# Gated scan: keys and queries made once and repeated by products with identity columns

## The chip, the cores and the metric

The kernel runs on one core of a Trainium2 chip. The metric is the device time of one execution in microseconds (us); lower is better. TensorE does the matrix products into PSUM, VectorE and ScalarE read PSUM and write SBUF, and each engine works through its own instruction stream and waits on semaphores for the others.

## What is computed

The program is a chain of twelve layers on an input of 2 x 1024 tokens of 128 features, each after a normalisation and with a residual. The change lies in one of them, the gated scan of layer 0 (16 heads of 8 features):

```python
q = (x @ Wq).reshape(b, s, H, HD)
k = (x @ Wk).reshape(b, s, H, HD)
v = (x @ Wv).reshape(b, s, H, HD)
fg = jax.nn.sigmoid(x @ Wf + bf).reshape(b, s, H, HD)
def step(state, inp):
    qt, kt, vt, gt = inp
    state = state * gt[..., None] + vt[..., None] * kt[..., None, :]
    out_t = jnp.einsum('bhij,bhj->bhi', state, qt)
    return (state, out_t)
```

The state of a head is an 8 x 8 matrix: row i follows value feature i, column j key feature j.

## The kernel before

The stage "scan" lies between the normalisation "ln0b", which leaves the normalised input turned in `xnT` (features on partitions, 2048 tokens along the free dimension), and the normalisation "mix0_norm" of its result `mixed`. A partition stands for one value feature (h, i); the scan over 1024 tokens runs along the free dimension, once for each key feature j of 0 to 7 and each of the two batch entries: 16 steps.

For step j each partition (h, i) needs the key feature (h, j), so each key feature must stand on the 8 partitions of its head. Before, a first block makes repeated weights for this: VectorE copies every eighth column of Wk and Wq eight times over (L601, 16 copies, into `krep_w` and `qrep_w`), and each step multiplies the whole input by them in float32. A second block, `scan_over_tokens`, then loops over the two batch entries:

- TensorE (L633, all raw and repeated products) makes values into `p_k[0]` and gates into `p_q`. Then, for each j, it makes repeated keys j+1 into one of two `p_k` banks and repeated queries j+1 into the only `p_q`, which it may write when step j's second multiply has read it, and then sums step j's products over j into `p_out` by matmuls with the identity (L666).
- ScalarE copies values to `vT` (L675), makes gates `gT` by a sigmoid (L677), and at the end copies `p_out` to `mixed` (L679). All of this belongs to one batch entry; the next one starts its values when the former has ended.
- VectorE does three instructions a step on 128 x 1024: `vk` = values x keys (L690, the first multiply), the scan `state` (L692), `sq` = state x queries (L700, the second multiply, into one of two buffers).

A float32 product of 512 columns is two TensorE instructions in the profile, so one of 1024 columns is four. Each stage ends with its semaphores cleared and a barrier of all engines. `G.loaded` counts the weights, fetched during the layer before ("ffn0a"). `E.W1T` and `E.W2T` are float32 tiles for a later layer (L777, L778), not written before its stage.

## Time and profile before

| | us |
|---|---|
| median of 3 runs (2415.73 to 2423.8) | 2417.51 |
| profiled execution, its own time | 2417.18 |
| its span, first to last instruction | 2415.5 |
| TensorE busy over the span | 2028.3 |
| VectorE busy over the span | 1601.8 |
| the scan's TensorE products begin | 76.33 |
| its last second multiply begins | 173.00 |

The spans of busy time say little on a chain of stages with different limits; the stretch of the scan, from 73 to 178 us, is to be read by itself. Times in the rows below are counted from the span's start.

### The profile page before, as it was taken

What the parts mean: (1) busy time and instruction counts of PE and PEld (TensorE: products, weight loads), DVE (VectorE), ACT (ScalarE), POOL (GpSimd) and SP (SyncE); (2) the same over time, 40 slices, a digit from 0 to 9 for tenths busy, and PEclk for the clock granted to TensorE, in tenths of its full rate; (3) what the DMA queues carried; (4) which work ended last, traced back from release to release, by engine and by line L of the source; (5) the groups of instructions that cost most, each with busy time, mean ns of one, the idle gap of its engine ahead of it and who ended that gap; (6) DMA issues with size and microseconds to landing.
All of it is one profiled execution on the core that took longest, in us unless ns stands there. A gap on an engine that the chain in (4) does not pass through costs nothing. (4 is left out here: it accounts for less than half of the span.)

```text
span 2415.5 us, 38870 instructions
## 1 busy us (share of the span) xinstructions
PE 2028.3 (84%) x13805; PEld 1328.1 (55%) x13805; DVE 1601.8 (66%) x3156; ACT 1299.8 (54%) x2475; POOL 486.0 (20%) x512
## 2 busy tenths in 40 slices
PE   5785473899999974679999999999999975994898
PEld 3454371333333324566666666666666664883788
DVE  6775445888888832557777777777777756457545
ACT  4113242377777762457666666666666643442443
POOL 2001333222122213442222222222222121002000
PEclk8897685799999995789999999999999986997899
DMA  8000023011011001100000000000000030000000
GB/s 181 0 0 1 25 62 123 21 38 29 28 28 33 24 3 46 41 17 3 5 5 7 5 5 5 8 5 5 5 8 5 1 123 1 1 1 1 1 1 19
DMA packets 74056, 55.69 MB, mean 23 GB/s; under 512 B 23663, under 2 KB 65583, under 8 KB 73743
## 3 DMA queue, kind: packets, MB, share of 16 engines
q1 hardware_dynamic: 71374, 48.11, 7.3%
q0 software_dynamic: 2496, 5.13, 0.7%
q8 instruction: 113, 1.85, 0.3%
q14 instruction: 73, 0.60, 0.1%
HBM read 37.97 MB, written 13.93 MB: 21 GB/s over the span
## 5 line engine op out<-in xcount | busy, mean ns | idle before, releaser
L1926 DVE CUSTOM_DVE_ANT_0 mix_h_weights<-mix_h_p_s,mix_h_bias 128x1024 f32<-128x1024 f32 x256 | 312.7, 1222 | 231.0 <-PE mix_h_p_s L1763 179.7
L1459 ACT ACTIVATE mix_a_e<-mix_a_p_e 128x512 f32<-128x512 f32 (+3 forms) x768 | 328.1, 499 | 124.3 <-PE mix_a_p_e L1411 118.6
L1875 ACT ACTIVATE mix_h_weights<-mix_h_weights,mix_h_neg_max 128x1024 f32<-128x1024 f32 x256 | 294.7, 1151 | 89.4 <-DVE mix_h_neg_max L1926 88.9
L1763 PE MATMUL mix_h_p_s<-mix_h_k,mix_h_q 128*128 128x512 f32 x1024 | 332.6, 446 | 2.9 <-POOL mix_h_k L1713 2.9
L1487 DVE TENSOR_REDUCE mix_a_part_max<-mix_a_p_s 128x2 f32<-128x1024 f32 (+1 forms) x256 | 282.5, 1152 | 24.6 <-PE mix_a_p_s L1387 16.1
L1774 PE MATMUL mix_h_p_t<-ident,mix_h_weights 128*128 128x128 f32 x2048 | 265.4, 272 | 0.0
L1763 PEld LDWEIGHTS mix_h_p_s<-mix_h_k,mix_h_q 128*128 128x128 f32 x1024 | 180.4, 189 | 152.8 <-issue 129.2
L1774 PEld LDWEIGHTS mix_h_p_t<-ident,mix_h_weights 128*128 128x128 f32 x2048 | 239.0, 141 | 35.5 <-issue 0.8
L1791 PE MATMUL mix_h_p_y<-mix_h_turned,mix_h_V 128*64 128x512 f32 x1024 | 247.7, 605 | 0.0
L1867 ACT COPY mix_h_turned<-mix_h_p_t 128x512 f32<-128x512 f32 x256 | 149.7, 585 | 169.9 <-PE mix_h_p_t L1774 168.3
L1411 PE MATMUL mix_a_p_e<-mix_qs,mix_ks 50*128 50x512 bf16 (+3 forms) x768 | 186.1, 331 | 15.4 <-ACT mix_a_e L1459 10.7
L1705 POOL TENSOR_SCALAR mix_h_bias<-dist 128x1920 f32<-128x1920 f32 x32 | 161.5, 5046 | 112.8 <-DVE mix_h_neg_max L1926 107.5
L1387 PE MATMUL mix_a_p_s<-mix_ks,mix_qs 48*128 48x512 bf16 (+3 forms) x768 | 144.7, 346 | 42.2 <-PEq L54 20.4
L1935 DVE COPY mix_h_turned<-mix_h_p_t 128x512 f32<-128x512 f32 x256 | 175.5, 686 | 2.0 <-PE mix_h_p_t L1774 2.0
L1425 PE MATMUL mix_a_p_y<-mix_a_e,mix_V 128*9 128x512 f32 (+3 forms) x1536 | 161.6, 493 | 4.9 <-ACT mix_a_y L1465 1.8
L1344 POOL TENSOR_SCALAR_AFFINE_SELECT mix_a_e<-mix_a_e 128x512 f32<-128x512 f32 x128 | 81.2, 634 | 367.7 <-ACT mix_a_e L1459 367.7
L1713 POOL CAST mix_h_k<-mix_h_k 64x512 fp32r<-64x512 f32 x64 | 39.0, 609 | 526.9 <-ACT mix_h_k L1853 526.7
L1411 PEld LDWEIGHTS mix_a_p_e<-mix_qs,mix_ks 50*128 50x128 bf16 x768 | 54.7, 94 | 138.7 <-ACT mix_a_e L1459 128.7
L1791 PEld LDWEIGHTS mix_h_p_y<-mix_h_turned,mix_h_V 128*64 128x64 f32 x1024 | 62.2, 136 | 94.8 <-issue 94.7
L1387 PEld LDWEIGHTS mix_a_p_s<-mix_ks,mix_qs 48*128 48x128 bf16 x768 | 42.4, 95 | 123.4 <-DVE mix_a_part_max L1487 59.2
L1484 DVE TENSOR_REDUCE mix_a_part_max<-mix_a_p_s 128x4 f32<-128x512 f32 (+1 forms) x64 | 61.0, 959 | 28.6 <-PE mix_a_p_s L1393 28.1
L1393 PE MATMUL mix_a_p_s<-mix_masks,mix_halves 64*128 64x128 bf16 x1024 | 79.3, 226 | 0.0
(573 smaller groups left out, 3585.8 us busy)
## 6 DMA issues: line engine op xcount, KB each, us to landing
ffn_raw<-in_L_ffn_W_dram SPq DMA_DIRECT2D x8, 512.0 KB, 7.4
mix_qs<-mix_q SPq DMA_DIRECT2D x32, 96.0 KB
mix_ks<-mix_k SPq DMA_DIRECT2D x32, 96.0 KB
mix_qs<-mix_q SPq DMA_DIRECT2D x32, 64.0 KB
mix_ks<-mix_k SPq DMA_DIRECT2D x32, 64.0 KB
ffn_wo<-in_L_attn_Wo_dram SPq DMA_DIRECT2D x64, 32.0 KB, 1.9
ffn_wg<-in_L_ffn_Wg_dram SPq DMA_DIRECT2D x4, 512.0 KB, 6.8
ffn_wu<-in_L_ffn_Wu_dram SPq DMA_DIRECT2D x4, 512.0 KB, 6.8
```

The source lines that it names most:

```text
L1387: mm = pe.matmul(slot[:, i, at:at + w], q[rows, n, j, g * P:(g + 1) * P], k_[rows, n, j, c * CH:c * CH + w], start=True, stop=False, skip_ ...
L1411: pe.matmul(p_e[at % 3][:, 0:w], k_[rows, n, j // 2, kt * P:(kt + 1) * P], q[rows, n, j // 2, q0:q0 + w], start=True, stop=True).then_inc( ...
L1425: mm = pe.matmul(p_y[32 * j:32 * j + VW, q0 - qc * CH:q0 - qc * CH + w], V[m // QUADS][:, unit + j, kt, :], e[:, (m * NG + n) % 3, j, 0:w] ...
L1459: act.activation(e[:, (m * NG + n) % 3, j % 2 * 2 + j // 2, 0:w], p_e[at % 3][:, 0:w], ACT.Exp).then_inc(e_done, 1)
L1487: ins = dve.tensor_reduce(part_max[:, :, pair, at], slot[:, :, 0:w], AX, ALU.max, negate=True)
L1705: pool.tensor_scalar(bias[u % 2][:, :], dist[:, :], float(np.float32(2.0 ** (-8.0 / (AH - u % AH)))), None, ALU.mult).then_inc(bias_ready, 1)
L1763: mm = pe.matmul(slot[:, keys], q1[u % 2][:, queries], k[u % 2][:, keys], start=(part == 0), stop=stop, skip_group_check=True)
L1774: mm = pe.transpose(p_t[j // TPC][:, j % TPC * P:(j % TPC + 1) * P], weights[g % 3][:, j * P:(j + 1) * P], C.ident[:, :])
L1791: mm = pe.matmul(p_y[half * AD:(half + 1) * AD, :], V[u // HC % 2][:, u % HC, j, :], turned[c][:, j, :], start=(pair == 0), stop=(pair == ...
L1875: act.activation(weights[g % 3][:, :], weights[g % 3][:, :], ACT.Exp, bias=neg_max[:, g % 4:g % 4 + 1], scale=-1.0, accum_out=sums[u % 2][ ...
L1926: dve.tensor_tensor_reduce(weights[g % 3][:, :], p_s[t % 2][:, :], bias[u % 2][:, at:at + SEQ], 1.0, 3.0e38, ALU.add, ALU.min, neg_max[:, ...
L1935: dve.tensor_copy(turned[t // TPC][:, TPC:TPB, at:at + P], p_t[1][:, :].rearrange("p (t a) -> p t a", a=P)).then_inc(t_second, 1)
```

## The change

The first block and the repeated weights are dropped. Keys and queries are now made once for each batch entry by a float32 product ("raw"), and split into two float32r parts: ScalarE copies the product to a high part, VectorE subtracts it from the product to get the low part. For each step the keys (and queries) are repeated by products of both parts with `pick[:, j, :]`, identity columns in float32r, four matmuls of 512 columns (`repeat`).

The loop over batch entries becomes one straight run of 16 steps. TensorE's order at the start is raw keys, raw values, raw gates, repeated keys 0, raw queries, repeated queries 0; VectorE makes the low part of the queries behind the scan of step 0. The four raw products of the second batch entry are put behind steps 2 to 5 (`EXTRA`), in the same two `p_k` banks that hold the repeated keys, and VectorE makes their low parts behind steps 5 and 6. `vT`, `gT` and the parts have one buffer for each batch entry; `vk`, `state` and `sq` move into the expert tiles `E.W1T`.

```diff
-            krep_w = S.sb("krep_w", [P, HD, D])
-            qrep_w = S.sb("qrep_w", [P, HD, D])
-            with nc.Block() as block:
-                @block.vector
-                def _(dve):
-                    dve.wait_ge(G.loaded, 16 * 9)
-                    for j in range(HD):
-                        for rep, w in ((krep_w, W["Wk"]), (qrep_w, W["Wq"])):
-                            dve.tensor_copy(rep[:, j, :].rearrange("p (h i) -> p h i", i=HD),
-                                            w[:, j:D:HD].unsqueeze(2).to_broadcast([P, H, HD]))
-            scan_over_tokens(nc, C, S, W, bf, krep_w, qrep_w, xnT, mixed)
+            scan_over_tokens(nc, C, S, G, E, W, bf, xnT, mixed)
...
+    STEPS_OF = BATCH * HD
+    EXTRA = {2: "v", 3: "f", 4: "k", 5: "q"}
+    pick = S.sb("pick", [P, HD, D], F32R)
+    vT = [S.sb(f"vT{b}", [P, SEQ]) for b in range(BATCH)]
+    gT = [S.sb(f"gT{b}", [P, SEQ]) for b in range(BATCH)]
+    kT = [[S.sb(f"kT{b}_{part}", [P, SEQ], F32R) for part in ("high", "low")] for b in range(BATCH)]
+    qT = [[S.sb(f"qT{b}_{part}", [P, SEQ], F32R) for part in ("high", "low")] for b in range(BATCH)]
+    scratch = ([E.W1T[:, e:e + 2, :].rearrange("p e f -> p (e f)") for e in range(0, NEXP, 2)]
+               + [E.W2T[:, e:e + 2, :, :].rearrange("p e m d -> p (e m d)") for e in range(0, NEXP, 2)])
+    sq, state = scratch[0:2], scratch[2]
+    vk = scratch[3]
...
+    uses = [("k", 0), ("v", 0)]
+    for s in range(STEPS_OF):
+        uses.append(("K", s))
+        if s - 1 in EXTRA:
+            uses.append((EXTRA[s - 1], 1))
+    USE = {entry: k for k, entry in enumerate(uses)}
+    RAW = [("k", 0), ("v", 0), ("f", 0), ("q", 0)] + [(EXTRA[s], 1) for s in sorted(EXTRA)]
+    def bank_of(entry):
+        return {("f", 0): p_q, ("q", 0): p_out}[entry] if entry not in USE else p_k[USE[entry] % 2]
...
         @block.tensor
         def _(pe):
+            def free_bank(entry):
+                if USE[entry] >= 2:
+                    what, n = uses[USE[entry] - 2]
+                    if what == "K":
+                        wait(pe, vk_done, n + 1)
...
+            def raw(entry):
+                if entry in USE:
+                    free_bank(entry)
+                what, b = entry
+                for c in range(SEQ // CH):
+                    mm = pe.matmul(bank_of(entry)[:, c * CH:(c + 1) * CH], W["W" + what][:, :],
+                                   xnT[:, b * SEQ + c * CH:b * SEQ + (c + 1) * CH], start=True, stop=True)
+                mm.then_inc(raw_ready, 1)
+            def repeat(dst, j, parts):
+                for c in range(SEQ // CH):
+                    for x in range(2):
+                        mm = pe.matmul(dst[:, c * CH:(c + 1) * CH], pick[:, j, :], parts[x][:, c * CH:(c + 1) * CH],
+                                       start=(x == 0), stop=(x == 1))
+                return mm
+            def k_of(s):
+                b, j = s // HD, s % HD
+                free_bank(("K", s))
+                wait(pe, low_done, 2 * b + 1)
+                repeat(p_k[USE["K", s] % 2], j, kT[b]).then_inc(k_ready, 1)
+            def q_of(s):
+                b, j = s // HD, s % HD
+                wait(pe, g_stored, 1)
+                wait(pe, low_done, 2 * b + 2)
+                wait(pe, sq_done, s)
+                repeat(p_q, j, qT[b]).then_inc(q_ready, 1)
+            pe.wait_ge(G.loaded, 16 * 9)
+            for entry in RAW[:3]:
+                raw(entry)
+            pe.wait_ge(pick_ready, 1)
+            k_of(0)
+            raw(RAW[3])
+            q_of(0)
+            for s in range(STEPS_OF):
+                b, j = s // HD, s % HD
+                if s + 1 < STEPS_OF:
+                    k_of(s + 1)
+                    q_of(s + 1)
+                if s in EXTRA:
+                    raw((EXTRA[s], 1))
+                if j == 0:
+                    wait(pe, out_stored, b)
+                wait(pe, sq_done, s + 1)
+                for t in range(TPB):
+                    mm = pe.matmul(p_out[:, t * D:(t + 1) * D], sq[s % 2][:, t * P:(t + 1) * P], C.ident[:, :],
+                                   start=(j == 0 and t % TPC == 0), stop=(j == HD - 1), skip_group_check=True)
+                mm.then_inc(summed, 1)
         @block.scalar
         def _(act):
+            def store(entry):
+                what, b = entry
+                p = bank_of(entry)
+                wait(act, raw_ready, RAW.index(entry) + 1)
+                if what == "v":
+                    act.copy(vT[b][:, :], p[:, :]).then_inc(v_stored, 1)
+                elif what == "f":
+                    act.activation(gT[b][:, :], p[:, :], ACT.Sigmoid, bias=bf[:, 0:1]).then_inc(g_stored, 1)
+                else:
+                    act.copy((kT if what == "k" else qT)[b][0][:, :], p[:, :]).then_inc(high_done, 1)
+            for entry in RAW:
+                store(entry)
+            for b in range(BATCH):
+                wait(act, summed, (b + 1) * HD)
+                act.copy(mixed[:, b * TPB:(b + 1) * TPB, :], p_out[:, :].rearrange("p (t d) -> p t d", d=D)
                          ).then_inc(out_stored, 1)
         @block.vector
         def _(dve):
+            def low(what, b):
+                parts = (kT if what == "k" else qT)[b]
+                wait(dve, high_done, 2 * b + (2 if what == "q" else 1))
+                dve.tensor_tensor(parts[1][:, :], bank_of((what, b))[:, :], parts[0][:, :].bitcast(F32), ALU.subtract
+                                  ).then_inc(low_done, 1)
+            for j in range(HD):
+                ins = dve.tensor_copy(pick[:, j, :].rearrange("p (h i) -> p h i", i=HD),
+                                      C.ident[:, j:D:HD].unsqueeze(2).to_broadcast([P, H, HD]))
+            ins.then_inc(pick_ready, 1)
+            low("k", 0)
+            for s in range(STEPS_OF):
+                b = s // HD
+                wait(dve, v_stored, b + 1)
+                wait(dve, g_stored, b + 1)
+                wait(dve, k_ready, s + 1)
+                dve.tensor_tensor(vk, vT[b][:, :], p_k[USE["K", s] % 2][:, :], ALU.mult).then_inc(vk_done, 1)
+                wait(dve, vk_done, s + 1)
+                dve.tensor_tensor_scan(state, gT[b][:, :], vk, 0.0, ALU.mult, ALU.add).then_inc(scanned, 1)
+                if s == 0:
+                    low("q", 0)
+                wait(dve, scanned, s + 1)
+                wait(dve, q_ready, s + 1)
+                wait(dve, summed, s - 1)
+                dve.tensor_tensor(sq[s % 2], state, p_q[:, :], ALU.mult).then_inc(sq_done, 1)
+                if s - 1 in EXTRA and EXTRA[s - 1] in "kq":
+                    low(EXTRA[s - 1], 1)
```

## Rows read from the trace of the kernel before

**Rows 1.** The page's first line.
```profile
span 2415.5 us, 38870 instructions
```
**Rows 2.** Windows: length, busy us of PE, PEld, DVE, ACT, POOL, PEclk, DMA, GB/s.
```profile
80.00:130.00 50.00, 47.20 (x204) 28.15 (x202) 37.77 (x24) 6.21 (x6) 0.00 (x0) 1.00 0.00 0
130.00:179.00 49.00, 43.12 (x193) 26.32 (x192) 38.53 (x28) 3.73 (x4) 0.00 (x0) 0.99 0.00 0
```
**Rows 3.** Groups of lines by shape, 73 to 178 us: busy, mean ns, idle before.
```profile
L690 DVE TENSOR_TENSOR scan_vk<-scan_vT,scan_p_k 128x1024 f32<-128x1024 f32 x16 | 19.5, 1220 | 21.9 <-ACT scan_gT L677 16.0 <-PE scan_p_k L633 5.9
```
**Rows 4.** Timeline of a middle step: start, duration, engine, line; idle before in brackets.
```profile
98.87 1.88 PE L633 MATMUL scan_p_q<-xnT,scan_qrep_w 128*128 x4
100.59 1.95 PE L666 MATMUL scan_p_out<-ident,scan_sq 128*128 128x128 f32 x16
102.37 1.88 PE L633 MATMUL scan_p_k<-xnT,scan_krep_w 128*128 x4
...
104.29 1.22 DVE L690 TENSOR_TENSOR scan_vk<-scan_vT,scan_p_k 128x1024 f32<-128x1024 f32 x1 [0.42 <-PE scan_p_k L633]
```
**Rows 5.** Timeline of VectorE, steps 0 and 1, without waits.
```profile
87.05 1.22 DVE L700 TENSOR_TENSOR scan_sq<-scan_state,scan_p_q 128x1024 f32<-128x1024 f32 x1
88.19 1.21 DVE L690 TENSOR_TENSOR scan_vk<-scan_vT,scan_p_k 128x1024 f32<-128x1024 f32 x1
89.44 2.29 DVE L692 TENSOR_TENSOR_SCAN scan_state<-scan_gT,scan_vk 128x1024 f32<-128x1024 f32 x1
91.76 1.22 DVE L700 TENSOR_TENSOR scan_sq<-scan_state,scan_p_q 128x1024 f32<-128x1024 f32 x1
```
**Rows 6.** Timeline of all engines: start of the scan, batch boundary, last step.
```profile
73.43 0.23 DVE L601 COPY scan_krep_w<-ffn_Wk 128x128 f32<-128x128 f32 x1 [2.57 <-PEq L54]
...
76.33 3.45 PE L633 MATMUL scan_p_k<-xnT,ffn_Wv 128*128 x4 [4.29 <-PEq L594]
...
79.62 1.88 PE L633 MATMUL scan_p_q<-xnT,ffn_Wf 128*128 x4
...
80.85 1.28 ACT L677 ACT_TABLE_LOAD   x1
...
82.14 1.11 ACT L677 ACTIVATE scan_gT<-scan_p_q,ffn_bf 128x1024 f32<-128x1024 f32 x1
...
83.47 1.22 DVE L690 TENSOR_TENSOR scan_vk<-scan_vT,scan_p_k 128x1024 f32<-128x1024 f32 x1 [7.78 <-ACT scan_gT L677]
...
123.53 1.22 DVE L700 TENSOR_TENSOR scan_sq<-scan_state,scan_p_q 128x1024 f32<-128x1024 f32 x1
...
132.95 1.22 DVE L690 TENSOR_TENSOR scan_vk<-scan_vT,scan_p_k 128x1024 f32<-128x1024 f32 x1 [8.20 <-ACT scan_gT L677]
...
173.00 1.22 DVE L700 TENSOR_TENSOR scan_sq<-scan_state,scan_p_q 128x1024 f32<-128x1024 f32 x1
```
**Rows 7.** Timeline of ffn0b: float32r matmuls (three lie between) and subtractions.
```profile
240.07 0.39 PE L362 MATMUL ffn0b_p_up<-ffn0b_xT_low,ffn_up 128*128 128x512 f32 x1
...
241.01 0.39 PE L362 MATMUL ffn0b_p_up<-ffn0b_xT_low,ffn_up 128*128 128x512 f32 x1
241.18 2.50 DVE L427 TENSOR_TENSOR ffn0b_hidden_low<-ffn0b_whole,ffn0b_hidden_high 128x512 fp32r<-128x512 f32 x4 [0.23 <-ACT ffn0b_hidden_high L404]
```
**Rows 8.** Timeline of TensorE and windows, ffn0a and ffn0b: gaps and granted clock.
```profile
54.91 0.47 PE L381 MATMUL ffn0a_p_down<-ffn0a_hidden_high,ffn_down 128*128 128x512 f32 x1 [1.70 <-DVE ffn0a_hidden_low L427]
...
56.86 0.63 PE L381 MATMUL ffn0a_p_down<-ffn0a_hidden_low,ffn_down 128*128 128x512 f32 x1
...
57.29 0.63 PE L381 MATMUL ffn0a_p_down<-ffn0a_hidden_high,ffn_down 128*128 128x512 f32 x1
...
246.61 0.47 PE L381 MATMUL ffn0b_p_down<-ffn0b_hidden_high,ffn_down 128*128 128x512 f32 x1 [1.70 <-DVE ffn0b_hidden_low L427]
...
55.00:58.80 3.80, 3.80 (x12) 2.86 (x12) 1.98 (x4) 0.39 (x1) 0.00 (x0) 0.56 0.64 144
242.00:250.00 8.00, 5.77 (x24) 3.37 (x24) 6.34 (x11) 5.09 (x10) 0.00 (x0) 1.00 0.00 0
```

More of the change, by code:

```diff
@@ L629, in _ @@
         def _(pe):
-            with pe.Fori(0, BATCH) as b:
-                def product(dst, w):
-                    for c in range(SEQ // CH):
-                        mm = pe.matmul(dst[:, c * CH:(c + 1) * CH], w, xnT[:, ds(b * SEQ + c * CH, CH)],
-                                       start=True, stop=True)
-                    return mm
-                def k_of(j):
-                    if j == 0:
-                        pe.wait_ge(v_stored, b + 1)
-                    else:
-                        pe.wait_ge(vk_done, b * HD + j - 1)
-                    product(p_k[j % 2], krep_w[:, j, :]).then_inc(k_ready, 1)
-                def q_of(j):
-                    if j == 0:
-                        pe.wait_ge(g_stored, b + 1)
-                    else:
-                        pe.wait_ge(sq_done, b * HD + j)
-                    product(p_q, qrep_w[:, j, :]).then_inc(q_ready, 1)
-                pe.wait_ge(sq_done, b * HD)
-                product(p_k[0], W["Wv"][:, :]).then_inc(v_ready, 1)
-                product(p_q, W["Wf"][:, :]).then_inc(f_ready, 1)
-                k_of(0)
-                q_of(0)
-                for j in range(HD):
-                    if j + 1 < HD:
-                        k_of(j + 1)
-                        q_of(j + 1)
-                    if j == 0:
-                        pe.wait_ge(out_stored, b)
-                    pe.wait_ge(sq_done, b * HD + j + 1)
-                    for t in range(TPB):
-                        mm = pe.matmul(p_out[:, t * D:(t + 1) * D], sq[j % 2][:, t * P:(t + 1) * P], C.ident[:, :],
-                                       start=(j == 0 and t % TPC == 0), stop=(j == HD - 1), skip_group_check=True)
-                    mm.then_inc(summed, 1)
@@ new lines, in free_bank @@
+            def free_bank(entry):
[3 more added lines that the diff above has]
+                        wait(pe, vk_done, n + 1)
+                    elif what == "v":
+                        wait(pe, v_stored, n + 1)
+                    elif what == "f":
+                        wait(pe, g_stored, n + 1)
+                    else:
+                        wait(pe, low_done, 2 * n + (2 if what == "q" else 1))
+            def raw(entry):
[6 more added lines that the diff above has]
+                mm.then_inc(raw_ready, 1)
@@ L670, in _ @@
         @block.scalar
         def _(act):
-            with act.Fori(0, BATCH) as b:
-                act.wait_ge(vk_done, b * HD)
-                act.wait_ge(v_ready, b + 1)
-                act.copy(vT[:, :], p_k[0][:, :]).then_inc(v_stored, 1)
-                act.wait_ge(f_ready, b + 1)
-                act.activation(gT[:, :], p_q[:, :], ACT.Sigmoid, bias=bf[:, 0:1]).then_inc(g_stored, 1)
-                act.wait_ge(summed, (b + 1) * HD)
-                act.copy(mixed[:, ds(b * TPB, TPB), :], p_out[:, :].rearrange("p (t d) -> p t d", d=D)
+            def store(entry):
[4 more added lines that the diff above has]
+                    act.copy(vT[b][:, :], p[:, :]).then_inc(v_stored, 1)
+                elif what == "f":
+                    act.activation(gT[b][:, :], p[:, :], ACT.Sigmoid, bias=bf[:, 0:1]).then_inc(g_stored, 1)
+                else:
+                    act.copy((kT if what == "k" else qT)[b][0][:, :], p[:, :]).then_inc(high_done, 1)
@@ L683, in _ @@
         def _(dve):
-            with dve.Fori(0, BATCH) as b:
-                chain = Chain(dve, own, b * HD * 2)
-                dve.wait_ge(v_stored, b + 1)
-                dve.wait_ge(g_stored, b + 1)
-                for j in range(HD):
-                    dve.wait_ge(k_ready, b * HD + j + 1)
-                    dve.tensor_tensor(vk[:, :], vT[:, :], p_k[j % 2][:, :], ALU.mult).then_inc(vk_done, 1)
-                    dve.wait_ge(vk_done, b * HD + j + 1)
-                    dve.tensor_tensor_scan(state[:, :], gT[:, :], vk[:, :], 0.0, ALU.mult, ALU.add).then_inc(own, 1)
-                    dve.wait_ge(own, b * HD + j + 1)
-                    dve.wait_ge(q_ready, b * HD + j + 1)
-                    if j >= 2:
-                        dve.wait_ge(summed, b * HD + j - 1)
-                    else:
-                        dve.wait_ge(summed, b * HD)
-                    dve.tensor_tensor(sq[j % 2][:, :], state[:, :], p_q[:, :], ALU.mult).then_inc(sq_done, 1)
+            def low(what, b):
[3 more added lines that the diff above has]
+                                  ).then_inc(low_done, 1)
```

23 lines of the change are left out of this document (7 added, 16 removed).

## The prediction

> **What bounds the kernel now.** I read the page first, for the span of 2415.5 us on one core [rows 1]. The code puts every stage into a block that ends with a barrier of all engines, so the changed stage is a stretch with its own limit, and what it gains reaches the end whole. The windows by stage show the stretch: from 80 to 179 us TensorE is busy 47.2 of 50 and 43.1 of 49 us at granted clock 1.00 and 0.99 (2.4 GHz), and no DMA runs [rows 2]. The waits put a number on VectorE's loss: its multiply by the keys (L690) stood idle 21.9 us, 16.0 of them for the sigmoid at the two batch starts and 5.9 for the key products [rows 3].
>
> The timeline of a middle step shows why. The query products start at 98.87, the sums at 100.59, the next key products at 102.37: 1.72 us for a product of 1024 columns, 1.78 for the sums. With keys and queries a step costs TensorE 1.72 + 1.72 + 1.78 = 5.22 us, and L690 at 104.29 has waited 0.42 us for its keys [rows 4]. Where VectorE did not wait, at steps 0 and 1, its spacings are 1.25 (multiply to scan), 2.32 (scan to second multiply) and 1.14 (to the next multiply): 4.71 us a step [rows 5]. So TensorE sets the step, VectorE is 0.51 behind, and at the batch boundary the scan stands from 123.53 (last L700) to 132.95 [rows 6].
>
> **Cost of the new pieces.** *Repeat.* Four float32r matmuls of 512 columns. The nearest rows, in ffn0b, are spaced (241.01 - 240.07) / 4 = 0.235 us [rows 7]; I take 0.93 for a repeat, plus 0.20 from the last start's end to VectorE, as now (key products 102.37 + 1.72 + 0.20 = 104.29, where L690 starts [rows 4]). At 1.2 GHz such matmuls are 0.43 apart (57.29 - 56.86) [rows 8], a repeat 1.72. The step then costs TensorE 0.93 + 0.93 + 1.78 = 3.64, below VectorE's 4.71: VectorE becomes the bound. By the Trainium skill, "TensorE: Matmul & The Clock Gate", section "Back-to-back issue gap", a stream of 512-column matmuls sustains about 131 ns each, a repeat about 0.52; these rows show 0.235, and I sum by them.
>
> *Low part* (L690's shape: PSUM and SBUF in, but float32r out). No row shows it; the bounds are L690's spacing, 1.14 to 1.25 [rows 5], and ffn0b's float32r subtraction from SBUF, 2.50 / 4 = 0.63 for half the columns, 1.25 for all [rows 7]. I take 1.14. Four of them; two lie inside the first steps, two between steps 5 and 7.
>
> *Selection columns.* Eight VectorE copies instead of sixteen (the first at 73.43 [rows 6]), under the raw products, which TensorE needs until past 80; free. *Block removed*: TensorE starts near 73.5 instead of 76.33, since VectorE's first copy in that place is at 73.43 [rows 6]. *Loops made straight*: at the boundary of the old loop no gap shows beside the waits; nothing. *Scratch in the expert tiles*: same type and memory, and DMA share is 0.00 there [rows 2]; nothing.
>
> **The start, in order.** Raw k, v and f are 12 instructions, 5.16 us at full clock. Before, four at 1.2 GHz took 76.33 to 79.62 and the clock then rose [rows 6], about 3 us into the work. If it rises 3 us in, the products end at 73.5 + 3.0 + (5.16 - 1.5) = 80.2; if 6 us in, at 81.7. The key copy, key low part and value copy lie beside them. Then ScalarE has the table load (80.85 to 82.13 now, directly ahead of the sigmoid at 82.14 [rows 6]) and the sigmoid of 1.11; multiply 0 follows 0.22 later, as now (83.47). That is 82.3 to 83.1, or 83.5 if v is late as well; I take 82.8, 0.7 sooner than before. This leans on a table load that costs 1.28 and no more. The Trainium skill, "ScalarE: Activation LUTs", section "What ACT_TABLE_LOAD costs", adds a drain and comes to about 2.66 us, which would put all after it up to 1.4 later (2410.7); the row shows 0.01 us between load and sigmoid, so I leave it out.
>
> Now the change's own new wait. The raw queries run behind the first repeated keys, and VectorE makes their low part after scan 0: it starts 3.57 after multiply 0 (1.25 + 2.32) and ends 1.22 later, at 82.8 + 4.79 = 87.6. TensorE's first repeated queries wait for it, and behind that wait stand the keys of step 1 and the sums of step 0; on VectorE the second multiply of step 0 waits. TensorE has by then had nothing to do since the raw queries ended near 83.5, about 4 us. A gap of 1.70 us in ffn0a was followed by the half clock (the row at 54.91, then 0.56 in 55 to 58.8), an equal one in ffn0b (246.61) was not [rows 8]. Four us is well past both, so I expect 1.2 GHz here. Repeated queries 87.65 to 89.37, keys of step 1 to 91.1, multiply 1 at 91.3. (At 2.4 GHz: second multiply at 88.78, multiply 1 at 89.9.) Before it was at 88.19 [rows 5]: the change is 3.1 us behind at this point.
>
> **Steps 1 to 15.** Fifteen starts, 14 intervals of 4.71 = 65.9. Added to that, in steps 2 to 5 the raw products of batch 1 raise TensorE's work to 3.64 + 1.72 = 5.36. I follow both engines from multiply 2 (time 0). Its step's second multiply ends at 4.79, and TensorE then has queries 3, raw v, sums 2 and keys 4: these are ready at 4.79 + 0.06 + 0.93 + 1.72 + 1.78 + 0.93 + 0.20 = 10.41. Multiply 4 starts there instead of at 9.42, multiply 5 at 15.77. Multiply 6 would come at 15.77 + 4.71 = 20.48 (its keys are ready at 21.13), but has the key low part ahead of it: 20.48 + 1.14 = 21.62. Raw queries wait on TensorE for that low part, 0.1 us or so, and sums 5 and keys 7 behind them have over 1 us in hand. Multiply 7 comes 4.71 + 1.14 later at 27.47, multiply 8 at 32.18. Six plain steps are 28.26: the preparation of batch 1 costs 3.92, of it 2.28 low parts and 1.64 TensorE. ScalarE's copies and sigmoid lie beside. The 9.4 us of the old boundary are gone.
>
> So the last second multiply ends at 91.3 + 65.9 + 3.9 + (1.25 + 2.32 + 1.22) = 165.9, against 173.00 + 1.22 = 174.2 before [rows 6]: 8.3 sooner. Sums, copy and norm behind it stay. Only, TensorE idles about 2 us before the last sums, where it idled 1.4; should the clock fall there they take up to 1.8 longer; I put 0.4. Sum: -7.9 us. The profiled execution took 2417.18 (its span and 1.7 around it), 0.3 under the median of the runs. Forecast 2417.2 - 7.9 = 2409.3.
>
> **The rivals.** *A, the clock holds through the gap.* For: 1.70 idle in ffn0b cost nothing [rows 8]. Then multiply 1 is at 89.9, 1.4 more won: 2407.9. Chance 0.14.
>
> *B, the clock keeps falling in the steps (slower).* TensorE now idles 1.07 of every 4.71 us. At 1.2 GHz a step is 2 x 3.64 = 7.28, 2.57 over the VectorE step. Three steps at the low clock eat the gain (7.9 / 2.57), six make it 0.3% slower; half of the 15, say 8, give 2409.3 + 20.6 = 2429.9. For: the fall after 1.70 us. Against: from 242 to 250 TensorE was busy 5.77 of 8 us, less than 3.64 of 4.71, and kept 1.00 [rows 8]; and a TensorE at half clock would have no idle time in these steps. Chance 0.06.
>
> *C, the repeats are no cheaper* (it doesn't do what it says: 0.43 an instruction at full clock). The step stays 5.22: multiply 1 at 91.3, 14 x 5.22 = 73.1, four raw products 6.9 between them, 4.8 to the end: 176.1, 1.9 later: 2419.1. Against: the ffn0b rows have the same shapes and types [rows 7]. Chance 0.05.
>
> *D, the skill's rate of 131 ns.* TensorE would then not show in steps 2 to 5 (1.64 less), and repeated queries and keys at the start would be shorter by some 0.4 each: about 2407. The measured 0.235 speaks against it. Chance 0.03.
>
> **How the numbers follow.** The forecast has 0.72. Its bounds: start 0.5 sooner to 0.7 later; the low clock at the start 0 to 3 us; last sums 0 to 1.8; a low part up to 0.1 more each; these give 2407 to 2414. With A and D, and with runs of before that lie 8 us apart (2415.7 to 2423.8), the range is 2404 to 2414. B and C are left out of it. A measurement of this kernel tells about 0.3% (7.25 us) from no change, so faster means below 2410.3, and the forecast lies close to that line: of its 0.72 I give 0.41 to the faster side, 0.31 to the same. With A and D faster is 0.58, same with C 0.36, slower (B) 0.06.
>
> **What the changed profile would show.** Four float32r matmuls about 0.235 apart in each repeat; multiplies 4.71 apart in steps 8 to 15, with no wait for TensorE; some 3.9 us extra between multiplies 2 and 8; no gap between batches; first multiply near 82.8; second multiply of step 0 late by its wait for queries, with the granted clock at 0.5 around 87 to 92; last second multiply ending near 166. I am wrong if the multiplies still wait for TensorE in the plain steps, if the granted clock is at half for several of them, or if the first multiply is later than 84.

## The result and the profile after

| us | before | after |
|---|---|---|
| median of the timed runs, 22 of each | 2424.10 (2415.63 to 2427.09) | 2413.55 (2405.51 to 2418.37) |
| profiled execution, its own time | 2417.18 | 2417.55 |
| its span | 2415.5 | 2415.8 |
| first statistics of ln0b to those of mix0_norm | 116.1 | 108.1 |

The ratio after to before is 0.9964 [0.9954, 0.9975], which is -8.7 us on 2424.10 (-11.2 to -6.1); the medians lie 10.55 us apart. Against the 2417.51 that was shown ahead of the prediction the change gives only -3.96, where -8.2 was forecast, and the two profiled executions differ by 0.4. So there are two things to read: what the changed stage does, and why the totals don't show it.

**The changed stage.** The page after, first lines:

```profile
span 2415.8 us, 38868 instructions
...
PE 2020.5 (84%) x13821; PEld 1336.9 (55%) x13821; DVE 1604.9 (66%) x3152; ACT 1300.4 (54%) x2476; POOL 486.1 (20%) x512
```

TensorE is busy 7.8 us less than before (2028.3), VectorE 3.1 more (1601.8). The statistics of the norms (line L145), two groups of before and then the same two of after; the numbers behind the count are ns of one, then the first and last start:

```profile
L145 DVE BATCH_NORM_STATS2 ln0b_stats<-X x16: 260/276/294, 62.1 to 65.7; 128x6 f32<-128x128 f32 x16
...
L145 DVE BATCH_NORM_STATS2 mix_norm_stats<-mix_mixed x16: 262/277/294, 178.2 to 181.8; 128x6 f32<-128x128 f32 x16
```

```profile
L145 DVE BATCH_NORM_STATS2 ln0b_stats<-X x16: 261/279/296, 61.3 to 64.8; 128x6 f32<-128x128 f32 x16
...
L145 DVE BATCH_NORM_STATS2 mix_norm_stats<-mix_mixed x16: 261/276/295, 169.4 to 172.9; 128x6 f32<-128x128 f32 x16
```

They mark the stage off: 178.2 - 62.1 = 116.1 before, 169.4 - 61.3 = 108.1 after, 8.0 less. It also began 0.8 sooner after, which no edit explains; times below are compared from the stage's start where that matters. VectorE's groups by line and shape after, 72 to 168 us (the view of [rows 3]):

```profile
L736 DVE TENSOR_TENSOR moe_W1T<-scan_vT,scan_p_k 128x1024 f32<-128x1024 f32 x16 | 19.5, 1216 | 6.2 <-ACT scan_gT L707 4.0 <-PE scan_p_k L659 2.2
...
L723 DVE TENSOR_TENSOR scan_kT_low<-scan_p_k,scan_kT_high 128x1024 fp32r<-128x1024 f32 x2 | 2.4, 1220 | 3.7 <-ACT scan_kT_high L709 3.7
```

The first multiply now waits 6.2 us instead of 21.9: the sigmoid once (4.0) instead of twice, the keys 2.2 instead of 5.9. A low part takes 1.22 us, as the multiply does. The timeline after has the start, the steps that carry batch 1, a plain step and the end (the views of [rows 4 to 6]):

```profile
80.18 1.28 ACT L707 ACT_TABLE_LOAD   x1
...
81.48 1.11 ACT L707 ACTIVATE scan_gT<-scan_p_q,ffn_bf 128x1024 f32<-128x1024 f32 x1
...
82.69 1.22 DVE L736 TENSOR_TENSOR moe_W1T<-scan_vT,scan_p_k 128x1024 f32<-128x1024 f32 x1 [4.02 <-ACT scan_gT L707]
...
86.15 1.20 DVE L723 TENSOR_TENSOR scan_qT_low<-scan_p_out,scan_qT_high 128x1024 fp32r<-128x1024 f32 x1
...
87.50 0.47 PE L659 MATMUL scan_p_q<-scan_qT_high,scan_pick 128*128 128x512 f32 x1 [4.03 <-DVE scan_qT_low L723]
...
88.78 1.22 DVE L744 TENSOR_TENSOR moe_W1T<-moe_W1T,scan_p_q 128x1024 f32<-128x1024 f32 x1 [1.43 <-PE scan_p_q L659]
88.86 0.63 PE L659 MATMUL scan_p_k<-scan_kT_low,scan_pick 128*128 128x512 f32 x1
89.29 0.63 PE L659 MATMUL scan_p_k<-scan_kT_high,scan_pick 128*128 128x512 f32 x1
...
90.48 1.22 DVE L736 TENSOR_TENSOR moe_W1T<-scan_vT,scan_p_k 128x1024 f32<-128x1024 f32 x1 [0.48 <-PE scan_p_k L659]
...
95.97 0.40 PE L659 MATMUL scan_p_q<-scan_qT_high,scan_pick 128*128 128x512 f32 x1
96.20 0.40 PE L659 MATMUL scan_p_q<-scan_qT_low,scan_pick 128*128 128x512 f32 x1
...
105.87 1.22 DVE L736 TENSOR_TENSOR moe_W1T<-scan_vT,scan_p_k 128x1024 f32<-128x1024 f32 x1 [1.16 <-PE scan_p_k L659]
...
127.64 1.22 DVE L736 TENSOR_TENSOR moe_W1T<-scan_vT,scan_p_k 128x1024 f32<-128x1024 f32 x1
...
132.36 1.21 DVE L736 TENSOR_TENSOR moe_W1T<-scan_vT,scan_p_k 128x1024 f32<-128x1024 f32 x1
...
164.21 1.22 DVE L744 TENSOR_TENSOR moe_W1T<-moe_W1T,scan_p_q 128x1024 f32<-128x1024 f32 x1
...
165.49 2.05 PE L694 MATMUL scan_p_out<-ident,moe_W1T 128*128 128x128 f32 x16 [1.67 <-DVE moe_W1T L744]
```

Float32r matmuls start 0.23 us apart at full clock. Multiply 8 to 9 (127.64 to 132.36) takes 4.72 without a wait. The loss sits at the start: TensorE stood 4.03 us for the low part of the queries, and multiply 1 came 7.79 after multiply 0, where it took 4.72 before. Windows after, columns as in [rows 2]:

```profile
72.00:80.00 8.00, 7.39 (x11) 3.26 (x12) 2.40 (x9) 1.86 (x2) 0.00 (x0) 0.60 0.00 0
...
86.00:93.00 7.00, 5.50 (x22) 4.29 (x23) 5.06 (x5) 0.00 (x0) 0.00 (x0) 0.76 0.00 0
130.00:170.00 40.00, 29.97 (x192) 24.98 (x190) 35.55 (x27) 2.03 (x2) 0.00 (x0) 1.00 0.00 0
...
354.60:899.30 544.70, 456.74 (x4328) 167.88 (x4328) 408.85 (x560) 360.13 (x833) 117.87 (x179) 0.91 0.12 36
```

Within the steps the granted clock falls to 1.2 GHz once, in 86 to 93, and it stays at 2.4 GHz in the plain steps with TensorE busy 29.97 of 40 us.

**The totals.** The last window is the stacked attention (first statistics of ln1b to those of ln1c), whose code the change doesn't touch. Before it was:

```profile
361.70:901.10 539.40, 452.60 (x4328) 166.66 (x4328) 408.87 (x560) 359.96 (x833) 117.86 (x179) 0.91 0.12 36
```

The same 4328 matmuls took TensorE 456.74 us instead of 452.60, while VectorE and ScalarE agree within 0.2 us, and the stage took 544.7 instead of 539.4. Together with the stages between (+1.7) and behind (+2.1), less the 0.8 ahead, this hides the 8.0 us in the profiled pair (0.3 in the span). The other runs show how common that is. Sorted by time, the 22 of each kernel leave a widest gap (2419.16 to 2422.61 before, 2412.54 to 2414.55 after) that I use to part them. The parting is made after the fact and is rough: 17 runs of before timed beside experiments 9 and 10 leave no such gap.

| | shorter runs: number, mean | longer runs: number, mean |
|---|---|---|
| before | 7, 2417.13 | 15, 2424.96 |
| after | 11, 2409.13 (mean granted clock 0.9129) | 11, 2417.03 (0.9083) |
| after - before | -8.0 | -7.9 |

Like with like the change gives the 8 us that the stage shows; the traces of experiments 1 to 15 test this in another way below. Before, too, the shorter runs have the higher clock: of 19 runs timed beside the first experiments, 11 average 2417.67 at 0.9139 and 8 average 2425.69 at 0.9101. The profiled execution of before and two of the three shown runs were of the shorter kind, 15 of its 22 are of the longer, and the profiled one of after is of the longer.

### The profile page after: what moved, and what is told of

Same layout as the page of the kernel before. It is cut to its first block and busy times, and to the rows that moved or that the text cites. A ratio compares the mean times of both kernels' runs of the same rounds, so it can differ in the third digit from the quotient of the medians.

```text
span 2415.8 us, 38868 instructions
## 1 busy us (share of the span) xinstructions
PE 2020.5 (84%) x13821; PEld 1336.9 (55%) x13821; DVE 1604.9 (66%) x3152; ACT 1300.4 (54%) x2476; POOL 486.1 (20%) x512
```

## Experiments

**1. Repeats in float32.**

```diff
...
-                    for x in range(2):
-                        mm = pe.matmul(dst[:, c * CH:(c + 1) * CH], pick[:, j, :], parts[x][:, c * CH:(c + 1) * CH],
-                                       start=(x == 0), stop=(x == 1))
+                    mm = pe.matmul(dst[:, c * CH:(c + 1) * CH], pick[:, j, :], parts[0][:, c * CH:(c + 1) * CH],
+                                   start=True, stop=True)
...
```

The identity columns and the stored keys and queries are float32 here; the low parts are still subtracted, but not multiplied.

> The changed kernel with one thing undone: the repeats are float32 products of one part (identity columns and the stored keys and queries in float32; the low parts are still subtracted, but not multiplied). Measure: scan stage, from the first statistics of ln0b to the first of mix0_norm (116.1 us before, 108.1 after). Theory: the gain needs TensorE to fall behind VectorE in a step. A repeat then costs 4 x 0.43 = 1.72 again, a step 5.22 on TensorE, and the four raw products come on top: 14 x 5.22 + 4 x 1.72 = 80.0 from multiply 1 to multiply 15 instead of 70.15, and about 1 us more at the start: stage 119, multiplies waiting for TensorE in every step, 5.22 apart in steps 9 to 15. Rival (the gain is the batch boundary alone, the rate of the repeats is hidden): stage stays 108 to 109, multiplies 4.71 apart.

Ratio 1.0028 [1.0015, 1.0041]; stage 121.0, where 119 was expected. Its group of the first multiply, 72 to 180 us, and a plain step from its timeline:

```profile
L735 DVE TENSOR_TENSOR moe_W1T<-scan_vT,scan_p_k 128x1024 f32<-128x1024 f32 x16 | 19.5, 1222 | 16.6 <-PE scan_p_k L658 12.5 <-ACT scan_gT L706 4.1
```

```profile
151.17 1.88 PE L658 MATMUL scan_p_k<-scan_kT_high,scan_pick 128*128 128x512 f32 x4
152.89 1.88 PE L658 MATMUL scan_p_q<-scan_qT_high,scan_pick 128*128 128x512 f32 x4
153.19 1.22 DVE L735 TENSOR_TENSOR moe_W1T<-scan_vT,scan_p_k 128x1024 f32<-128x1024 f32 x1 [0.52 <-PE scan_p_k L658]
154.61 1.95 PE L693 MATMUL scan_p_out<-ident,moe_W1T 128*128 128x128 f32 x16
```

Each repeat is 1.72 again (152.89 - 151.17), the steps 5.22 to 5.32, and the keys are waited for 12.5 us. Multiply 1 to 15 took 80.46, against 70.15 after and 81.24 before. The cheap repeat is needed; overlapping the batches without it brings 0.8 us, as the raw products then cost TensorE nearly what the boundary did, and the late queries make the first interval 10.31 instead of 4.72, which turns the whole into a loss of 4.9 in the stage.

**2. No overlap of the batches.**

```diff
...
-                if s in EXTRA:
-                    raw((EXTRA[s], 1))
...
+                if s + 1 == HD:
+                    for e in sorted(EXTRA):
+                        raw((EXTRA[e], 1))
+                    k_of(s + 1)
+                    q_of(s + 1)
...
```

> The changed kernel with one thing undone: the raw products of the second batch entry come only after the sums of step 7, with their low parts, so that the second entry starts as the old loop did. Theory: steps are 4.71 throughout with no wait between multiplies 2 and 7; at the boundary sums, four raw products, the two low parts and repeated keys 8 stand in a row, multiply 8 comes about 15.9 us after multiply 7 (4.71 in a plain step). Multiply 1 to 15: 13 x 4.71 + 15.9 = 77.1 instead of 70.15, stage about 115.1, 1 us under before: the float32r repeats alone are nearly eaten by two more raw products at each start. Rival (the repeats bring the gain, the overlap little): stage at most 110.

Ratio 0.9993 [0.9978, 1.0008]; stage 112.9. Its boundary on VectorE:

```profile
116.42 1.22 DVE L739 TENSOR_TENSOR moe_W1T<-scan_vT,scan_p_k 128x1024 f32<-128x1024 f32 x1
...
129.55 1.23 DVE L726 TENSOR_TENSOR scan_kT_low<-scan_p_k,scan_kT_high 128x1024 fp32r<-128x1024 f32 x1 [8.34 <-ACT scan_kT_high L712]
...
132.41 1.21 DVE L739 TENSOR_TENSOR moe_W1T<-scan_vT,scan_p_k 128x1024 f32<-128x1024 f32 x1
```

The interval at the boundary is 15.99 (before 13.00), multiply 1 to 15 takes 77.26. The stage is shorter than expected because its clock had already risen at 71.4 and its first multiply came at 79.79. So the gain is of both parts together: from multiply 1 to 15 the repeats alone give 81.24 - 77.26 = 4.0, the overlap alone 0.8 (experiment 1), and both 11.1.

**3. Raw queries first**, and their low part ahead of step 0.

```diff
-    RAW = [("k", 0), ("v", 0), ("f", 0), ("q", 0)]
+    RAW = [("k", 0), ("q", 0), ("f", 0), ("v", 0)]
...
             low("k", 0)
+            low("q", 0)
...
-                if s == 0:
-                    low("q", 0)
...
```

> The changed kernel with the start reordered: raw keys, raw queries, raw gates, raw values, and the low part of the queries made before multiply 0, where VectorE stands idle 4.0 us in the changed kernel. Theory: multiply 0 about 1 us later (behind the fourth raw product), but its step then has no wait for queries: multiply 1 comes 4.71 after multiply 0 instead of 7.79. Stage 106 to 107 (lower end if the granted clock stays at 1.00 over the about 3 us that TensorE idles before queries 1). Rival (the cost at the start is the number of raw products, not the wait for the low part): stage 108 to 109.

One run, 2408.15; stage 107.1. Two windows and two multiplies:

```profile
86.00:90.00 4.00, 1.26 (x3) 1.10 (x4) 3.93 (x4) 0.00 (x0) 0.00 (x0) 0.85 0.00 0
90.00:93.00 3.00, 3.00 (x17) 2.81 (x17) 2.97 (x2) 0.00 (x0) 0.00 (x0) 0.64 0.00 0
```

```profile
83.79 1.22 DVE L736 TENSOR_TENSOR moe_W1T<-scan_vT,scan_p_k 128x1024 f32<-128x1024 f32 x1 [2.21 <-ACT scan_vT L704]
...
94.37 1.22 DVE L736 TENSOR_TENSOR moe_W1T<-scan_vT,scan_p_k 128x1024 f32<-128x1024 f32 x1 [1.06 <-PE scan_p_k L659]
```

The first interval is 4.73 instead of 7.79, so the late queries do cost 3.1. Of that only 1 us reached the stage, by the first trace of after: the values, now last, put the first multiply 1.0 later within it (83.79 - 61.4 = 22.4, against 82.69 - 61.3 = 21.4), and the clock, after TensorE had been idle for 3.27, fell in the steps behind and cost another 1.1.

**4. The gap filled** with repeats that nobody needs.

```diff
             raw(RAW[3])
+            wait(pe, v_stored, 1)
+            for n in range(4):
+                repeat(p_k[1], 1, kT[0])
             q_of(0)
```

> The changed kernel with four more repeats of keys 1 (written over by the real ones) put between the raw queries and repeated queries 0, where TensorE stood idle for 4.03 us. Nothing else moves. Theory: the idle time made the granted clock fall (0.76 in 86 to 93 us of the changed kernel's trace). Filled, the clock stays at 1.00 there, keys 1 take 0.93 instead of 1.7, and multiply 1 comes 7.1 to 7.2 after multiply 0 instead of 7.79; multiplies 1 to 15 unchanged at 70.15. Rival (the fall came from somewhere else, or costs nothing): 7.8 again.

One run, 2413.60; stage 105.6. Its windows, and multiplies 0 and 1:

```profile
86.00:93.00 7.00, 5.61 (x32) 4.37 (x31) 6.93 (x5) 0.00 (x0) 0.00 (x0) 1.00 0.01 2
...
123.00:132.00 9.00, 7.51 (x40) 7.03 (x41) 7.79 (x7) 1.02 (x1) 0.00 (x0) 0.81 0.01 2
```

```profile
79.89 1.22 DVE L739 TENSOR_TENSOR moe_W1T<-scan_vT,scan_p_k 128x1024 f32<-128x1024 f32 x1 [2.98 <-ACT scan_gT L710]
...
87.11 1.21 DVE L739 TENSOR_TENSOR moe_W1T<-scan_vT,scan_p_k 128x1024 f32<-128x1024 f32 x1
```

With the gap filled the clock holds in 86 to 93 and the first interval is 7.22 instead of 7.79, so the fall costs 0.57 against this trace of after and, as experiments 11 to 15 show, 1.2 to 1.3 against the others. In the six traces that keep this order with the gap open (the four of after, experiments 2 and 9) the clock fell there each time, and in the one with the gap filled it did not: the gap does cause the fall. But the clock fell later, at 125.6 to 129.0 in plain steps, and one step became 5.86. (The stage is shorter than that of after mainly because its clock had risen at 71.0: the first multiply came 18.4 us into it, not 21.4.)

**5. Before, once more.**

> The kernel before, unchanged, for a second trace. Its runs lie in two groups, 2415.6 to 2419.2 and 2422.6 to 2427.1 us; the profiled one was of the lower. Theory: the scan stage is the same (116 us), and where the total differs it differs in later stages, above all the stacked attention (539.4 us in the first trace of before, 544.7 in that of after), with the granted clock. Rival (the change made the later stage slower): the stacked attention stays at 539 to 540 here.

2417.56; stage 116.6, stacked attention 540.0. Multiplies 1 to 15 took 81.24, to the hundredth as in the first trace. The stacked attention came out as the rival had it, but with a total of the shorter kind it doesn't tell the two apart; experiments 11 to 15 take that up.

**6. Queries first, and batch 1 spread in halves** over steps 0 to 6.

```diff
...
+    HALVES = {0: ("k", 0, 2), 1: ("q", 0, 1), 2: ("q", 1, 2), 3: ("f", 0, 1), 4: ("f", 1, 2), 5: ("v", 0, 1), 6: ("v", 1, 2)}
...
                     k_of(s + 1)
+                    if s == 0:
+                        raw(("k", 1))
                     q_of(s + 1)
+                if s and s in HALVES:
+                    raw((HALVES[s][0], 1), *HALVES[s][1:])
...
```

> Start as in the run with the queries first, and the second batch entry's raw products spread: raw keys whole into TensorE's idle time before queries 1, the other three as halves, one half a step in steps 1 to 6. A half adds 0.86, so a step needs 3.64 + 0.86 = 4.50 of TensorE, under VectorE's 4.71. Theory: no wait of the multiplies for keys after multiply 1; multiply 1 to 15 is 14 x 4.71 + 2 low parts of 1.14 = 68.2 instead of 70.15, multiply 1 at 4.7 after multiply 0, no fall of the clock at 88: stage 104 against 108.1 (116.1 before). Rival (halves collide with the single key bank): 70 or more.

One run, 2410.79; stage 105.9, where 104 was expected. Multiply 1 to 15 took 69.89, against 68.2 expected and 70.15 after. But one low part of batch 1 now lies ahead of multiply 1, so the fairer count is from multiply 0: 75.75, against 77.94 after. The clock fell at 93.2, and the step under it took 6.71; with the second half of a raw product behind the repeated queries the next step took 5.10.

**7. The same with batch 1's low parts on GpSimd**, from a float32 copy in SBUF.

```diff
...
+                pool.tensor_tensor(parts[1][:, :], whole[what], parts[0][:, :].bitcast(F32), ALU.subtract).then_inc(low_done, 1)
...
-                if s in (0, 3):
-                    low("k" if s == 0 else "q", 1)
...
```

> The same, with the two low parts of the second batch entry taken from VectorE: ScalarE copies the raw product a second time in float32, and GpSimd subtracts. Theory: VectorE has only its three instructions left in the steps; multiply 1 to 15 is 14 x 4.71 = 65.9, stage about 102, 14 us under before: total ratio to before about 0.994. Rival (GpSimd's two subtractions slow VectorE while they run): the intervals in which they run are longer than 4.71 by more than 1.14 in sum 2.3, and nothing is won against the run before.

Ratio 0.9959 [0.9946, 0.9972]; stage 103.6, where 102 was expected. Its timeline:

```profile
86.44 2.36 POOL L732 TENSOR_TENSOR scan_kT_low<-moe_W2T,scan_kT_high 128x1024 fp32r<-128x1024 f32 x1 [18.40 <-ACT moe_W2T L716]
86.94 4.01 DVE L755 TENSOR_TENSOR_SCAN moe_W1T<-scan_gT,moe_W1T 128x1024 f32<-128x1024 f32 x1
...
102.34 2.38 POOL L732 TENSOR_TENSOR scan_qT_low<-moe_W2T,scan_qT_high 128x1024 fp32r<-128x1024 f32 x1 [13.53 <-ACT moe_W2T L716]
...
102.53 1.22 DVE L759 TENSOR_TENSOR moe_W1T<-moe_W1T,scan_p_q 128x1024 f32<-128x1024 f32 x1
103.67 1.21 DVE L753 TENSOR_TENSOR moe_W1T<-scan_vT,scan_p_k 128x1024 f32<-128x1024 f32 x1
```

The scan under the first subtraction took 4.01 instead of 2.29, more than the 1.14 that a low part costs on VectorE. It ended at 90.95, 2.15 after the subtraction, so nearly its own length later, as if it had waited; one pair of instructions, on an engine whose spans are rough, only suggests this. The second lay over the two multiplies, which read one operand from PSUM, and they kept 1.22 and 1.21. The Trainium skill, "Advanced Engine Details and Errata", section "GPSIMD Details", says that GpSimd shares a read and a write interface with VectorE and that they conflict where VectorE reads two inputs from SBUF; this trace agrees, with 1.72 us lost by the scan, both of whose inputs lie in SBUF. Multiply 0 to 15 took 75.33, against 75.75 in experiment 6, each with one fall of the clock: 0.4 by this move instead of the 2.3 of two low parts. The rest of the shorter stage is the start, where the clock had risen earlier.

**8. and 9. TensorE kept busy in the normalisation ahead** by matmuls that nobody needs: on top of experiment 7, and on the kernel after alone.

```diff
...
+                    def keep_busy(columns):
+                        if warm:
+                            pe.matmul(idle[:, 0:columns], C.ident[:, :], C.dist[:, 0:columns], start=True, stop=True)
+                    for n in range(4):
+                        keep_busy(CH)
                     for g in range(tiles // TPC):
...
                         mm.then_inc(turned_ok, 1)
+                        keep_busy(CH // 2 if g + 1 < tiles // TPC else CH)
...
```

> The same, with float32 products that nobody reads put on TensorE in the normalisation ahead (ln0b), before, between and after its transposes, so that the granted clock is up when the scan begins. In the run without overlap the clock had happened to rise before the scan, and multiply 0 stood 2.9 us sooner than in the changed kernel. Theory: four raw products at 2.4 GHz, multiply 0 about 3 us sooner than in the run before (near 80.8 on the same start of the stage), stage 99. Rival (the clock does not rise in ln0b, whose transposes are short and spread): multiply 0 within 0.5 us of the run before.

> The changed kernel unaltered in the scan, with only the unread float32 products put on TensorE in ln0b. Theory: what moves the start of the scan from run to run is the granted clock at its first products: multiply 0 came 11.3 us after the block's first VectorE copy started when the clock rose 5 us into it (changed kernel: 10.1 after 72.61) and 7.2 after it when the clock was up before. With the clock held up: multiply 0 between 7.0 and 7.6 us after the first VectorE copy of the block (10.1 in the changed kernel), stage about 105, the rest as in the changed kernel (multiply 1 to 15 70.15, 1.1 more if the clock falls once in the steps). Rival (the late first multiply belongs to the order of the products): 10 again.

On top of 7: ratio 0.9952 [0.9934, 0.9970], stage 103.7, where 99 was expected. The clock was up from 38.6, but in experiment 7 it had risen at 71.4 by itself, so the two starts are alike (first multiply 19.3 and 19.6 us into the stage). Alone: ratio 0.9966 [0.9952, 0.9980], stage 106.3, first multiply 80.33 - 62.0 = 18.3 us into it instead of 21.4; the clock still fell after the gap at the start (at 85.9; first interval 7.98), and one fall at 126.9 cost 1.15. A warm start is worth 0 to 3.1 us, by when the clock would have risen anyhow; the totals don't resolve it.

**10. Halves in the gap between repeated keys and queries**, with the order of 3, the busy TensorE of 8, and all on VectorE.

```diff
...
                     k_of(s + 1)
+                    if s in HALVES:
+                        raw((HALVES[s][0], 1), *HALVES[s][1:])
                     q_of(s + 1)
...
-                if s in EXTRA:
-                    raw((EXTRA[s], 1))
...
```

> Queries first, unread products in ln0b, low parts on VectorE, and the halves of the raw products put between repeated keys and repeated queries, where TensorE stands and waits for VectorE, instead of behind the repeated queries (there every second step took 5.10). Theory: the halves vanish in the idle time: intervals of 4.71 and two of 5.86 (low parts), multiply 1 to 15 67.1 to 67.2, multiply 0 near 7.7 to 8.2 us after the block's first copy; stage 102 with the clock held, 103 if it falls once. Ratio to before 0.994. Rival (halves delay the queries as much as the keys): 5.1 remains.

Median 2408.95, ratio 0.9946 [0.9929, 0.9963]; stage 101.8. Its group of the first multiply, 72 to 168 us; the window of the scan; and a step with half a raw product:

```profile
L744 DVE TENSOR_TENSOR moe_W1T<-scan_vT,scan_p_k 128x1024 f32<-128x1024 f32 x16 | 19.4, 1214 | 2.2 <-ACT scan_vT L712 2.2
```

```profile
71.00:166.00 95.00, 78.00 (x425) 58.53 (x424) 82.81 (x79) 12.79 (x13) 0.20 (x1) 1.00 0.00 1
```

```profile
106.46 0.40 PE L667 MATMUL scan_p_k<-scan_kT_low,scan_pick 128*128 128x512 f32 x1
106.70 1.02 PE L659 MATMUL scan_p_k<-xnT,ffn_Wf 128*128 128x512 f32 x2
107.47 1.22 DVE L744 TENSOR_TENSOR moe_W1T<-scan_vT,scan_p_k 128x1024 f32<-128x1024 f32 x1
107.70 0.47 PE L667 MATMUL scan_p_q<-scan_qT_high,scan_pick 128*128 128x512 f32 x1
```

The multiplies wait for no key any more. Half a raw product (0.86) fits between repeated keys and repeated queries, which have time until the scan ends, and it keeps TensorE busy there. Multiply 1 to 15 took 66.96; counted from multiply 0, as one low part lies ahead of multiply 1, it is 72.81, 5.1 less than after, and the clock held from 71.0 to 166.3. This is the best version: it beats both kernels by the stage (101.8 against 108.1 and 116.1), though its ratio's interval still overlaps that of after.

**11. to 15. Both kernels again, without an edit**, to see which level the unchanged stages take.

> The changed kernel again, for a second trace. Theory: plain steps 4.71, multiply 1 to 15 70.15 (71.3 if the clock falls once in the steps); the first multiply where the clock lets it (7 to 11 us after the first copy of the block); total in 2405.5 to 2418.4, the upper group if the stacked attention takes 544.7 or more, the lower if it takes about 540.

> The kernel before, unchanged, third trace. Theory (either kernel draws one of two lengths for the stacked attention): over four new traces, two of each kernel, at least one of before shows about 545 us there and a total over 2422, or one of after shows about 540 and a total under 2410. Rival (the change sets it): before stays at 539 to 540, after at 544.7.

> The changed kernel, unchanged, third trace. Theory: stacked attention 540 or 545 and a total that differs by as much (2405 to 2410, or 2413 to 2418); scan stage 107 to 108.5 in either case, or 105 to 106 if the clock happens to be up at its start. Rival: 544.7 again.

> As the third trace of before: about 545 us in the stacked attention with a total over 2422, or 540 with a total under 2420; scan stage 116 to 117.

> As the third trace of after: 540 with a total under 2410, or 545 with a total of 2413 to 2418; scan stage 107 to 108.5, or 105 to 106 with an early clock.

| us | time | stage of the scan | multiply 0 to 1 | multiply 1 to 15 | stacked attention |
|---|---|---|---|---|---|
| after_again | 2413.40 | 107.4 | 8.45 | 70.14 | 544.7 |
| before_third | 2416.49 | 116.1 | 4.72 | 81.24 | 540.2 |
| after_third | 2415.91 | 107.5 | 8.51 | 70.15 | 544.6 |
| before_fourth | 2419.60 | 116.8 | 4.72 | 81.24 | 541.2 |
| after_fourth | 2416.13 | 109.1 | 8.45 | 71.27 | 546.3 |

The stage repeats: 116.1 to 116.8 in four traces of before, 107.4 to 109.1 in four of after. Inside it the start varies. In the three new traces of after the clock rose 2.8 to 4.1 us into the scan's products, and it fell around the end of the gap, so that the repeated queries and most of the keys of step 1 ran at 1.2 GHz. Multiply 1 came 8.45 to 8.51 after multiply 0, not 7.79. Multiplies 0 and 1 of after_third and a window between them:

```profile
82.31 1.22 DVE L736 TENSOR_TENSOR moe_W1T<-scan_vT,scan_p_k 128x1024 f32<-128x1024 f32 x1 [2.98 <-ACT scan_gT L707]
...
90.82 1.22 DVE L736 TENSOR_TENSOR moe_W1T<-scan_vT,scan_p_k 128x1024 f32<-128x1024 f32 x1 [0.32 <-PE scan_p_k L659]
```

```profile
87.00:90.00 3.00, 2.88 (x7) 2.34 (x8) 0.72 (x1) 0.00 (x0) 0.00 (x0) 0.50 0.00 0
```

The stacked attention was 539.4 to 541.2 in all four of before and 544.6 to 546.3 in all four of after, so the expectation of at least one mixed result did not come. Yet the change alone doesn't set it: experiments 1, 3 and 7, with the same code behind the scan, took 540.5, 540.7 and 540.5. And among the timed runs both kernels have both kinds.

What the kinds differ by can be read from the 17 traces. In the seven whose stacked attention took 539.4 to 541.2 the granted clock there was at 1.2 GHz for about 93 to 98 us (summed over windows of 1 us), in the ten with 543.0 to 546.3 for about 103 to 111; some 10 us more at half clock is, as an estimate, 5 us of TensorE's work. And the time less the stage of the scan is 2299.6 to 2303.0 in the seven and 2304.9 to 2309.5 in the ten, whatever was done to the scan. So the totals go by the clock of the unchanged stages. Why the clock falls more often there in some executions stays open, and so does why all four traces of before were of the shorter kind.

## Why the prediction was right or wrong

**Wrong: the level the sum was made on.** The step that failed is the base of the sum, "The profiled execution took 2417.18 (its span and 1.7 around it), 0.3 under the median of the runs." That agreement was of two numbers from the same, shorter kind of run: the three runs were 2415.73, 2417.51 and 2423.8, and of 22 only 7 were of the first kind. After, 11 of 22 were. So against the shown median the change measures -3.96, against its own 22 runs of before -10.55, and within either kind -8.0 and -7.9. The spread of 8 us was seen, but used for the range alone; it is as large as the whole gain. On the 22-run median of before the same sum would have said 2424.1 - 7.9 = 2416.2; the median of after lies lower still, and inside the stated range, by luck: with 11 runs of either kind it falls in the middle of the gap, at 2413.55, a time that no run took.

**Right: the stage.** It became 8.0 shorter in the first pair of traces, forecast 7.9; over the four traces of each it is 7.0 to 9.4. VectorE is the bound of the plain steps at 4.71 to 4.72, without a wait for TensorE; repeats start 0.23 apart; the boundary's gap is gone.

**The start: two misses that cancel in the first trace, right in the others.** Multiply 0 was taken at 82.8, 0.7 sooner. It came at 82.69 in a stage that began 0.8 sooner, so in the old count at 83.5, no sooner at all: the clock rose 5.7 us into the work, at the late end of the 3 to 6 us reckoned with, where the value lay nearer the early one. The clock's price in the gap was taken at 1.4 and was 0.57 against experiment 4: the repeated queries still ran at full speed (88.78 is the time reckoned for 2.4 GHz), and the clock fell at 88.6, while the keys of step 1 ran (two of them start 0.43 apart). Thus 7.79 between multiplies 0 and 1 instead of 8.5, and multiply 1 ended up 3.1 behind before, as forecast, by luck in this trace. In the three later traces of after neither miss is there: the clock rose 2.8 to 4.1 us into the work, multiply 0 came 20.0 to 20.6 us into the stage (21.3 to 22.0 in the four traces of before), and the first interval was 8.45 to 8.51, which puts the clock's price at 1.2 to 1.3.

**Small terms.** Batch 1's preparation cost 70.15 - 14 x 4.71 = 4.2 instead of 3.92; the extra lies at multiply 4, whose keys came 1.24 late rather than 0.99 (105.87, with 1.16 of wait). The 0.4 for the last sums at low clock was not needed in this trace: TensorE idled 1.67 us and the sums took 2.05 at 1.00.

**The rivals.** A (the clock holds) falls: the clock fell after the gap in all four traces of after, once at a smaller price than reckoned and three times near it. B's mechanism exists, but singly: in experiments 4 and 9 and in after_fourth the clock fell once in the plain steps, for 1.1 us each, not 2.57 a step. C is what experiment 1 built: multiplies 1 to 15 took 80.46 where C reckoned 80.0, but the stage lost 4.9 against before instead of 1.9, as the first interval was 10.31 and not 8.5. D falls: matmuls start 0.23 apart, a repeat takes 0.93, not 0.52. The table load: the Trainium skill, "ScalarE: Activation LUTs", section "What ACT_TABLE_LOAD costs", adds a drain of about 1.38 us to the load; here the load of 1.28 began at 80.18, 0.02 after the copy before it had ended, and the sigmoid started at 81.48, 0.02 after the load, so that no drain shows and the price taken holds.

## What to carry to other kernels

Make the sum on a stage, and compare it stage by stage: a change of 8 us in 2400 showed there in every trace (107.4 to 109.1 us against 116.1 to 116.8) and was invisible in the totals of one pair, because one untouched stage alone moved by 5 us with the granted clock. Where the spread of the shown runs is as large as the gain, say on which level the base lies, and doubt a median of three. Once TensorE has slack in a step, fill its gaps with the work of the next batch in pieces that fit (here 0.86 us between keys and queries): it costs nothing there, where whole products behind the queries cost 0.65 and 1.24.

## What the runs showed of the hardware

- TensorE's granted clock rose 5.7 us into the scan's products in one trace of after, 2.8 to 4.1 us in the other three, and before they began in other runs (up at 71.4 in experiments 2 and 7), and the first multiply came 18.4 to 21.4 us after the stage's start in five traces with the same order of work ahead of it (experiment 4 and the four of after).
- It fell after 4.03 us without work (after; around the end of 4.02 us in the other three traces of it), after 3.27 us (experiment 3), and at 125.6 in steps that leave TensorE about a quarter idle (experiment 4), while the same steps of after kept 1.00 from 130 to 170.
- The mean granted clock goes with the time in the mean of many runs (0.9129 at 2409.13 and 0.9083 at 2417.03, 11 runs each), while single runs scatter (0.909 at 2409.59, 0.911 at 2415.53). The unchanged stacked attention took 539.4 to 541.2 us with about 93 to 98 us at 1.2 GHz, and 543.0 to 546.3 with about 103 to 111.
- While a GpSimd subtraction of 2.36 us ran, a scan on VectorE with both inputs in SBUF took 4.01 us instead of 2.29; under another of 2.38, two multiplies with one input in PSUM kept their 1.22.
